# Pairing the context and sum matmuls of neighbouring attention steps in an eight-core audio tower kernel

**Trace summary.** The page is one execution under the profiler, slowest core; times in us unless marked ns, Lnnn a source line. Parts: engine busy times, 40 slices in busy tenths (PEclk is TensorE's granted clock), DMA queues, the critical chain, the costliest instruction groups (busy, mean ns, idle before and its releaser), DMA issues.

```text
span 893.4 us, 25458 instructions; the slowest of 8 cores (889.5 to 893.4 us)
## 1 busy us (share of the span) xinstructions
PE 846.2 (95%) x10080; PEld 600.1 (67%) x10080; DVE 562.1 (63%) x1647; ACT 524.6 (59%) x958; POOL 308.2 (35%) x373
## 2 busy tenths in 40 slices
PE   7997779999999999999999999999899999999995
PEld 3455657888875558887865468888755578878542
DVE  3344525876674687876746688766836768566366
ACT  2432237776645667767554667777455667765542
POOL 0002013565520254654501354546302445452011
PEclk9999898999999999999999999999999999999998
DMA  6893323443500143434300325343200333431000
GB/s 147 188 280 126 70 72 95 106 126 82 140 4 1 29 106 80 129 84 126 80 2 1 84 63 131 94 117 92 56 1 18 100 92 91 119 101 39 0 1 11
DMA packets 71472, 73.31 MB, mean 82 GB/s; under 512 B 9098, under 2 KB 68330, under 8 KB 71098
## 3 DMA queue, kind: packets, MB, share of 16 engines
q1 hardware_dynamic: 68366, 69.69, 29.7%
q10 hardware_dynamic: 2124, 1.72, 0.8%
q0 software_dynamic: 864, 0.29, 0.2%
HBM read 16.39 MB, written 0.99 MB: 19 GB/s over the span
## 4 chain that ended last, share of the span: by engine, by line
PE 81%; DVE 9%; ACT 3%; issue 2%; DMA 1%; ACTq 1%; SPq 1%; POOL 1%; DVEq 0%
PE psum L512 13%; PE psum L767 12%; PE psum L823 11%; PE psum L540 7%; PE psum L461 7%; PE psum L419 6%; PE psum L492 6%; PE psum L478 6%; PE psum L521 4%; PE psum L553 3%; DVE neg_max L1172 2%; PE psum L527 2%; PE psum L535 2%; DVE st L1147 1%; DVE s_tok L1426 1%
## 5 line engine op out<-in xcount | busy, mean ns | idle before, releaser
L865 ACT ACTIVATE probs<-psum 121x484 f32<-121x484 f32 x288 | 149.8, 574 | 79.6 <-PE psum L492 79.5
L1172 DVE TENSOR_REDUCE neg_max<-psum 121x8 bf16<-121x968 f32 x144 | 167.4, 1163 | 37.7 <-PE psum L461 30.2
L1496 POOL TENSOR_TENSOR rstd<-veps,minus_half 121x4 f32<-121x4 f32 x64 | 64.6, 1010 | 246.9 <-DVE veps L1156 246.9
L1078 ACT ACTIVATE h1T<-psum,ecols 128x484 f32<-128x484 f32 x128 | 83.9, 663 | 87.4 <-PE psum L767 82.9
L823 PE MATMUL psum<-h1T,w 128*128 128x484 f32 x256 | 123.6, 570 | 0.0
L767 PE MATMUL psum<-x1T,w 128*128 128x484 f32 x256 | 123.5, 571 | 0.0
L478 PE MATMUL psum<-q_stack,k_stack 96*128 96x121 bf16 (+1 forms) x1152 | 110.5, 219 | 0.0
L461 PE MATMUL psum<-k_stack,q_stack 96*128 96x121 bf16 (+1 forms) x1152 | 87.3, 219 | 14.1 <-DVE neg_max L1172 5.6
L461 PEld LDWEIGHTS psum<-k_stack,q_stack 96*128 96x128 bf16 (+1 forms) x1152 | 71.5, 98 | 42.4 <-issue 23.6
L492 PE MATMUL psum<-ident_b,neg_max 121*128 121x121 bf16 x1024 | 97.2, 217 | 0.9 <-DVE neg_max L1172 0.9
L512 PE MATMUL psum<-probs,v_one 121*32 121x121 f32 x2304 | 90.8, 275 | 1.0 <-issue 0.9
(11 more groups left out here) (148 smaller groups left out, 1390.8 us busy)
## 6 DMA issues: line engine op xcount, KB each, us to landing
q_stack<-q_part SPq DMA_DIRECT2D x216, 121.0 KB, 2.4
k_stack<-k_part SPq DMA_DIRECT2D x204, 121.0 KB, 2.4
x1T<-in_x SPq DMA_DIRECT2D x15, 468.8 KB, 5.1
w<-in_w SPq DMA_DIRECT2D x2, 2048.0 KB, 16.0
k_stack<-k_part ACTq DMA_DIRECT2D x12, 121.0 KB, 3.2
out<-acc SPq DMA_DIRECT2D x3, 242.0 KB
wo<-in_wo SPq DMA_DIRECT2D x1, 512.0 KB, 6.1
bo_rows<-in_bo_rows SPq DMA_DIRECT2D x1, 512.0 KB, 7.8
```

The costliest lines, as they stand in the source:

```text
L865: act.activation(probs[b % 2][0:T, half * C:(half + 1) * C], psum[0:T, 2 + half, 0:C], ACT.Exp, scale=MLA_SCALE if unit == 0 else EXP_SCAL ...
L1078: act.activation(h1T[:, c * C:(c + 1) * C], bank(c), ACT.Gelu, bias=ecol(f"bf1_{c}", e)).then_inc(gelu1_done.sem, 1)
L1172: dve.tensor_reduce(neg_max[b % 2][0:T, :].rearrange("p (a h) -> p a h", a=2), psum[0:T, 0:2, 0:C].rearrange("p a (h k) -> p a h k", h=HG) ...
L1496: pool.tensor_tensor(dst[0:T, 0:m], src[0:T, 0:m], minus_half[0:T, 0:m], ALU.pow).then_inc(rstd_sig.sem, 1)
```

**Starting point.**

| what | value |
|---|---|
| time, median of 3 | 897.14 us |
| profiled execution | 895.4 us, span of the slowest core 893.4 us |
| granted TensorE clock, mean | 0.985 of full speed |
| TensorE matmuls (PE) busy | 846.2 us, 95% of the span |
| VectorE (DVE) / ScalarE (ACT) / GpSimd (POOL) busy | 562.1 / 524.6 / 308.2 us |
| chain that ended last | PE 81%, DVE 9%, ACT 3% |
| `weigh` (L512): share of that chain | 13% |
| exponential of one half step (L865) | 288 of 574 ns |
| row maximum (L1172) | 144 of 1163 ns |
| idle time of PE ahead of `score_max` (L461) | 14.1 us |
| four transposes of z_tok (L527), from their start to that of the next block | 0.47 us (415.86 to 416.33 us) |
| wait for `neg_masked` in a latent attention step, at 455.65 us | 1.65 us |

**Task.**

```python
def _expert(x, Wqkv, bqkv, Wo, bo, g1, be1, W1, bf1, W2, bf2, g2, be2):
    qkv = x @ Wqkv.T + bqkv
    q, k, v = (to_heads(t) for t in jnp.split(qkv, 3, axis=-1))      # 8 heads of 16
    attn = softmax(einsum('bhqd,bhkd->bhqk', q * 16 ** -0.5, k))
    ctx = einsum('bhqk,bhkd->bhqd', attn, v)                          # back to (b, s, 128)
    x = layernorm(x + ctx @ Wo.T + bo, g1, be1)
    h = gelu(x @ W1.T + bf1)
    h = gelu(h @ W2.T + bf2)
    return layernorm(x + h, g2, be2)

eo = vmap(_expert)(x, ...)                        # 8 experts
out = einsum('ebsd,bse->bsd', eo, gated)          # gated: top 2 of softmax, renormalised
```

**Patch.** On TensorE, `weigh` no longer stands in every step. In the even steps (b = 0 and b = 2) it is called twice, for steps i-2 and i-1, behind `scores_by_key` of step i; in the odd steps it is left out. The last two of a stage stand at its end, as before. On VectorE, `norm_ctx` of an odd step 3 stays where it was (in the step b = 0 behind it), and that of step 1 goes from the step b = 2 to b = 3, behind the row maximum taken there. No instruction is added or removed, and no buffer changes.

```diff
@@ tensor, first() @@
                     scores_by_key(0, 0, b, b)
-                    if b:
-                        weigh(0, 0, b - 1, b - 1)
-                weigh(0, 0, G - 1, G - 1)
+                    if b == 2:
+                        weigh(0, 0, 0, 0)
+                        weigh(0, 0, 1, 1)
+                weigh(0, 0, 2, 2)
+                weigh(0, 0, 3, 3)
@@ tensor, turn() @@
                     scores_by_key(qq, unit, b, step)
-                    if i == 1:
+                    if i == 2:
                         pe.wait_ge(w_done.sem, w_done.at(q, -1))
-                    if i:
+                    if i and b % 2 == 0:
+                        weigh(*steps[i - 2])
                         weigh(*steps[i - 1])
                     more(unit - 1 if unit else E, b)
+                weigh(*steps[-2])
                 weigh(*steps[-1])
@@ vector, first() @@
-                    if b:
-                        norm_ctx(0, 0, b - 1, b - 1)
-                norm_ctx(0, 0, G - 1, G - 1)
+                norm_ctx(0, 0, 1, 1)
+                norm_ctx(0, 0, 3, 3)
@@ vector, turn() @@
                         row_max(*steps[i + 1])
-                    if i:
+                    if i and b == 0:
                         norm_ctx(*steps[i - 1])
+                    if b == 3:
+                        norm_ctx(*steps[i - 2])
                     more(unit - 1 if unit else E, b)
```

**Estimate beforehand.** TensorE was taken to set the pace in the attention stages. 897 - 12 (switching) + 5 (row-maximum waits) + 2 (late exponentials) = 892 us, stated as 891 us because the gain might be larger; range 881 to 902 us.

**Effect.** The kernel now needs 1.1% less time.

The changed kernel takes 0.9893 of the time before (95% interval 0.9879 to 0.9908): 9.6 us less of 897.14 us, where 6 us less had been forecast. Its profiled execution took 887.75 us, with a span of 885.8 us on the slowest core (before 895.4 and 893.4 us). In some executions the cores of one die run at a lower granted clock and take longer; the ratios and ranges here leave these out, and where a profiled execution was one of them, the lines come from a core of the other die.

A forecast was written before the change was run, and what follows sets the result against it.

The forecast's parts named there:

- The main cause: TensorE in the attention stages: no matmul goes; switching between full-width matmuls and weigh's 32-column tiles is saved, net 12 us.
- Price of a visit: TensorE around weigh: 0.09 us to enter and 0.19 us to leave, about 0.28 us beyond its work; 67 of 144 visits go.
- The step that was mis-sized: TensorE, bf16 scores directly meeting fp32 work of `more`: loading weights gives back 0.1 us, leaving 0.18 x 67 = 12 us.
- late exponentials: ScalarE, even steps: exponentials start about 1 us later, after the first weigh, but mostly catch up; 2 us lost.
- The strongest way to the other side: Late exponentials delay ScalarE's evacuations and reciprocals; TensorE waits 0.3 us in about 70 even steps, 21 us, ending at 906 us.
- New waits: TensorE, odd steps about 0.96 us shorter: waits for the row maximum, 5 us in all.
- The four steps without other work: TensorE, the four odd steps without transposes: 0.6 us of waiting for the row maximum in each.
- the steps with transposes: TensorE, some 30 odd steps with 0.47 us of transposes: about 0.1 us of waiting for the row maximum in each.

**Why the prediction was right in its mechanism and short in its size.**

**The main cause, right.** The prediction took the gain to be the switching between full-width matmuls and the 32-column tiles of the context and sum matmuls, saved once for every pair of steps, and this is what the runs show. The change takes the time to 0.9893 of what it was, and TensorE's busy time from 846.2 to 832.2 us for the same 10080 matmuls. With one of the two blocks of a pair moved ahead of the scores by key, so that the tiles are entered twice again while odd steps still hold none of them, the kernel took 1.0027 of the time before, with 846.9 us busy; with one more visit, 1.0160 and 859.8 us. The busy times rise by 14.7 and 12.9 us, the times by 12 us each, for 66 visits each: about 0.2 us a visit. The forecast had the direction and the mechanism; its 6 us were too few for the 9.6 measured, and the terms below say where.

**Price of a visit, right in sum.** The prediction read 0.09 us to enter the tiles and 0.19 us to leave them off block starts, 0.28 us in all. After the change the same blocks can be read without a border: four matmuls of scores take 0.21 in place of 0.31 us, the first half of weigh 0.42 in place of 0.44, the second 0.42 in place of 0.52 or 0.53, and the output projection behind it 0.93 in place of 0.97. That is 0.23 us ahead of transposes and 0.27 us ahead of a projection. The prediction had put 0.11 us of its 0.28 on the projection, the difference of 0.92 and 0.81 us between two projections in a row; only about 0.05 of it comes from weigh, as the same projection straight behind scores takes 0.87 us (331.17 to 332.04 us in the trace before). Smaller readings on the two halves of weigh made up for it.

The Trainium skill, page "TensorEngine Tiling (Array Packing)", section "Key Properties", says that changing the tiling mode drains TensorE. The trace agrees: 0.09 to 0.11 us appear in the block at each border between 128-column and 32-column work, and none where the latent rotation's projection (L587), itself on 32 columns, follows a weigh (0.42 us, 411.35 to 411.77 us in the trace before).

**The step that was mis-sized.** The prediction took back 0.1 us a visit, because bf16 scores would now meet fp32 work whose weights must be loaded first, and so came to 0.18 x 67 = 12 us. No row stood behind the 0.1, and no such charge shows: four matmuls of scores take 0.21 us ahead of the output projection, as ahead of more scores (403.31 to 403.52 us), and the projection is 0.04 us faster there, not slower. The visits that went were 71, not 67. At 0.23 to 0.27 us each that is 16 to 19 us, an estimate from the block starts, in place of 12. TensorE's busy time shows 14.0 us of it, 0.2 us a visit, because the modelled ends count a part of the new waits as busy.

**A term that no run confirms.** The prediction put 2 us on late exponentials. With four probability buffers, where they no longer wait for weigh, the kernel took 0.9905 against 0.9893 of the time before, so nothing was gained; but the interval of 0.4%, 3 us, is too wide to tell 2 us from none. The strongest way to the other side, 21 us lost through them, is ruled out: ScalarE idled 109.7 us for the first weigh and cost TensorE nothing that shows.

**New waits, near in sum and partly in kind.** 5 us were forecast, all for the row maximum in the short odd steps. The four steps without other work came out as forecast, 0.56 against 0.6 us each: scores take 0.77 us there in place of 0.21, though only 0.39 us count as idle.

```profile
150.81 0.38 PE L492 MATMUL psum<-ident_b,neg_max 121*128 121x121 bf16 x4
151.58 0.61 PE L461 MATMUL psum<-k_stack,q_stack 96*128 96x121 bf16 x8 [0.39 <-DVE neg_max L1176]
```

So did the steps with transposes where VectorE is on time: 0.56 us (411.43 to 411.99 us) in place of 0.47, 0.09 us each. But of the 9.0 us of idle time ahead of the next scores by query (5.6 before), 4.5 us lie in 14 steps in which VectorE itself is late, because its four `z_tok` operations in front of the row maximum got slower. The prediction did not see this, nor 2.9 us in which the output projection waits for `acc`, nor 1.4 us in which the transposes wait for `z_tok`. Less 1.5 us of older waits that is 6.2 us more idle time; with what the modelled ends hide, the waits took back more than the 5 us forecast, some 8 to 11 us, an estimate: the 16 to 19 us above less the 7.6 us by which the two profiled executions differ.

**What the prediction passed over.** It gave the move of the division on VectorE no price. With the division alone put back, the kernel took 1.0497 of the time before, 54 us more than with it moved: on the core read, 34.4 us of additional waits for `z_tok` and the row maximum, and a mean granted clock of 0.971 in place of 0.989. Nothing of this entered the forecast, as the change has both parts; it is why the pairing works.

**What stays open.** The two profiled executions differ by 7.6 us, the ratio of the two kernels says 9.6 us (8.3 to 10.9). The profiled execution before took 895.4 us, 1.7 us less than the median of 897.14 us, and the one after, 887.75 us, was an ordinary one; which accounts for about 2 us. What the slower `z_tok` costs in all is not measured by a run of its own.

**What to carry to other kernels.**

Small-tile matmuls inside a full-width stream cost a border in and a border out here, 0.1 us each and a little on the blocks beside them: count the visits, not the matmuls, and read the price off block starts, since the modelled durations hide it. Placing two visits together moves work out of every second step, so look for what that work had been covering (row maxima, accumulator tiles), and move the in-order waits of the other engines along with it: the same pairing without the VectorE move is a loss of 5%. An engine that visibly idles for a released buffer, as ScalarE did for 109.7 us, may still be off the path. And a moved operation can put two other engines' work side by side that stood apart before: look for operations that grew slower, and for what stands behind them.

**What was not expected of the hardware.**

`z_tok`, four VectorE operations from SBUF to SBUF, became slower though nothing of it changed. Timeline, kernel after and then before:

```profile
408.00 1.11 POOL L315 TENSOR_TENSOR q_part<-q_left,q_part 128x484 bf16<-128x484 f32 x1
408.06 1.91 DVE L1165 TENSOR_SCALAR z_tok<-s_tok,mv,rstd 121x128 f32<-121x128 f32 x4
```

```profile
412.20 1.10 POOL L315 TENSOR_TENSOR q_part<-q_left,q_part 128x484 bf16<-128x484 f32 x1
412.91 0.41 DVE L1190 TENSOR_TENSOR h1T<-psum,recip 128x242 f32<-128x242 f32 x1 [0.70 <-ACT recip L878]
413.24 1.10 DVE L1161 TENSOR_SCALAR z_tok<-s_tok,mv,rstd 121x128 f32<-121x128 f32 x4
```

Before, the division (from PSUM) stood in front and `z_tok` began as GpSimd's subtraction ended; now it begins 0.06 us after the subtraction has begun, and the four take 1.91 in place of 1.10 us. All of that is in one of the four: 23 of the 128 operations take 1.13 us, the first of its four each time, and the others 0.34. Each of the 23 begins 0.06 or 0.07 us after a subtraction of GpSimd has begun; of the 105 fast ones none overlaps with it, and before the change 19 overlapped with the last 0.1 us of it and stayed fast. Over the kernel the mean goes from 342 to 480 ns (128 operations, 35.5 to 53.7 us), which is most of VectorE's rise from 562.1 to 584.5 us; with the division put back the mean is 342 ns again on core 5. The Trainium skill, page "SBUF — State Buffer", section "Who interferes with whom", says that VectorE and GpSimd contend only for a shared port pair, which one holds exclusively. These rows fit that: the long operation takes about as long as the subtraction beside it (1.10 us). But no run here takes the GpSimd operation away, so the cause is not shown.

The price on TensorE is more than the 1.4 us of waiting for `z_tok`, as the row maximum stands behind it in VectorE's order. VectorE and TensorE, kernel after:

```profile
176.52 1.89 DVE L1165 TENSOR_SCALAR z_tok<-s_tok,mv,rstd 121x128 f32<-121x128 f32 x4
178.33 1.15 DVE L1176 TENSOR_REDUCE neg_max<-psum 121x8 bf16<-121x968 f32 x1
179.54 0.61 PE L461 MATMUL psum<-k_stack,q_stack 96*128 96x121 bf16 x8 [0.44 <-DVE neg_max L1176]
```

With 0.79 us less in front of it, this row maximum could have started about 0.5 us earlier, 0.63 us behind the start of its scores at 177.17 us, and the wait of 0.44 us would be gone. There are 14 such steps, with 4.5 of the 9.0 us that TensorE waits for row maxima; in the kernel before, the waits with the row maximum straight behind `z_tok` came to 1.3 us. So up to about 6 us of waits, an estimate, may be what is left to gain here.
